# Attention stage: key-value product moved ahead of the routed rows' transposes, logits moved behind the output product

## The edit

On PE, the key-value product of a batch moves from the start of the next iteration to the end of its own, behind `tokens_T` and ahead of `rows_T`. The logits move behind the output product and stand directly ahead of the counts. `rows_T` of the second router uses PSUM banks 6 and 7 in place of 4 and 5. On ACT, the exponentials of K come ahead of `route_norm`, and the copy of the next batch's transposed tokens (`tokens_T_high`) comes between `route_norm` and `route_evacuate`. On DVE, the mask of the key-value product and the low halves of the next batch's tokens come at the iteration's end, ahead of `route_low`. Three waits and one `keep_warm` bank change with it.

```diff
@@ -344,7 +344,7 @@
             return xT_first if r < NBAT and r % 2 == 0 else [r_xT_hi[:, :, :], r_xT_lo[:, :, :]]
 
         def route_bank(r):
-            return 0 if r < NBAT and r % 2 == 0 else 4
+            return 6 if r >= NBAT else 4 if r % 2 else 0
 
         def route_idx(r):
             return idx_first[:, r, :] if r < NBAT else r_idx[r % 2]
@@ -706,14 +706,17 @@
                 nc.scalar.activation(qk2[:, c, :], ps[:, 4 + c, :], ACT.Square, scale=1.0 / W_SCALE,
                                      bias=qk_bias[:, c:c + 1]).then_inc(s_qk2, 1)
 
+            def tokens_T_high(n, h, r):
+                act.wait_ge(s_atp, n + 1)
+                if r >= 1:
+                    act.wait_ge(s_vps, n)
+                for k in range(KD):
+                    nc.scalar.copy(a_xT_hi[:, k, :], ps[:, k, :]).then_inc(s_axhi, 1)
+
             def attend(n, h, r):
                 early, late, placed = r < NBAT, 1 <= r <= NBAT, r >= 2
-                if early:
-                    act.wait_ge(s_atp, n + 1)
-                    if r >= 1:
-                        act.wait_ge(s_vps, n)
-                    for k in range(KD):
-                        nc.scalar.copy(a_xT_hi[:, k, :], ps[:, k, :]).then_inc(s_axhi, 1)
+                if r == 0:
+                    tokens_T_high(0, 0, 0)
                 if placed:
                     route_exp(NBAT + n - 2, h, NBAT + r - 2)
                 if early:
@@ -736,8 +739,6 @@
                             act.wait_ge(s_ops, n - 1)
                         nc.scalar.activation(qf[r % 2][:, c, :], ps[:, 4 + c, :], ACT.Exp,
                                              scale=1.0 / (W_SCALE * R_SCALE)).then_inc(s_f, 1)
-                if late:
-                    route_norm(NBAT + n - 1, h, NBAT + r - 1)
                 if early:
                     for i in range(2):
                         act.wait_ge(s_fps, 2 * KD * n + KD + i + 1)
@@ -745,6 +746,10 @@
                             act.wait_ge(s_kvps, n - 1)
                         nc.scalar.activation(kt[r % 2][:, 2 * i:2 * i + 2, :], tok_banks(6)[:, 2 * i:2 * i + 2, :],
                                              ACT.Exp, scale=1.0 / (W_SCALE * R_SCALE)).then_inc(s_kt, 1)
+                if late:
+                    route_norm(NBAT + n - 1, h, NBAT + r - 1)
+                if r < NBAT - 1:
+                    tokens_T_high(n + 1, h if r % 2 == 0 else h + 1, r + 1)
                 if late:
                     route_evacuate(NBAT + n - 1, h, NBAT + r - 1)
 
@@ -786,9 +791,7 @@
 
             def rows_T(n, h, r):
                 b = route_bank(r)
-                if r > NBAT:
-                    pe.wait_ge(s_rxlo, KD * n)
-                elif 2 <= r < NBAT:
+                if 2 <= r < NBAT:
                     pe.wait_ge(s_rxlo, KD * (n - 1))
                 for j in range(NJ):
                     pe.wait_ge(s_rxn, NJ * n + j + 1)
@@ -919,16 +922,6 @@
                 if r == 0:
                     keep_warm(7, WARM_X1[1])
                 if late:
-                    pe.wait_ge(s_kt, 2 * (b + 1))
-                    pe.wait_ge(s_v, b + 1)
-                    for m in range(KD):
-                        mm = product(ps[:, 2, m * P:(m + 1) * P],
-                                     [(kt[rb % 2][:, j, m * P:(m + 1) * P], vt[rb % 2][:, j, m * P:(m + 1) * P])
-                                      for j in range(NJ)])
-                    mm.then_inc(s_kvps, 1)
-                if placed:
-                    logits(NBAT + n - 2, h, NBAT + r - 2)
-                if late:
                     pe.wait_ge(s_kv, b + 1)
                     pe.wait_ge(s_f, KD * (b + 1))
                     for bank, first, blocks in OUT_BANKS:
@@ -940,6 +933,7 @@
                                                   start=True, stop=True)
                     mm.then_inc(s_ops, 1)
                 if placed:
+                    logits(NBAT + n - 2, h, NBAT + r - 2)
                     counts(NBAT + n - 2, h, NBAT + r - 2)
                 if early:
                     pe.wait_ge(s_axlo, KD * (n + 1))
@@ -1000,12 +994,21 @@
                         if j % 2 == 1:
                             mm.then_inc(s_fps, 1)
                 if r == NBAT:
-                    keep_warm(7, WARM_TAIL[2])
+                    keep_warm(5, WARM_TAIL[2])
+                    pe.wait_ge(s_rdl, NBAT + n - 1)
+                    pe.wait_ge(s_req, NBAT + n - 1)
+                    pe.wait_ge(s_rpm, NBAT + n - 1)
                 if r < NBAT - 1:
                     tokens_T(n + 1, h if r % 2 == 0 else h + 1, r + 1)
+                if early:
+                    pe.wait_ge(s_kt, 2 * (n + 1))
+                    pe.wait_ge(s_v, n + 1)
+                    for m in range(KD):
+                        mm = product(ps[:, 2, m * P:(m + 1) * P],
+                                     [(kt[r % 2][:, j, m * P:(m + 1) * P], vt[r % 2][:, j, m * P:(m + 1) * P])
+                                      for j in range(NJ)])
+                    mm.then_inc(s_kvps, 1)
                 if late:
-                    if early:
-                        pe.wait_ge(s_f, KD * (n + 1))
                     rows_T(NBAT + b, h, NBAT + rb)
 
             pe.wait_ge(s_const, N_CONST + 4)
@@ -1271,6 +1274,20 @@
                 nc.vector.scalar_tensor_tensor(out=qk_lo[:, c, :], in0=ps[:, 4 + c, :], scalar=qk_bias_up[:, c:c + 1],
                                                in1=qk_hi[:, c, :], op0=ALU.add, op1=ALU.subtract).then_inc(s_qk, 1)
 
+            def mask_kv(n, h, r):
+                dve.wait_ge(s_kvps, n + 1)
+                if r >= 1:
+                    dve.wait_ge(s_ops, n)
+                nc.vector.tensor_tensor(kv[:, :, 0:P], ps[:, 2, 0:D].rearrange("p (m e) -> p m e", e=P),
+                                        same_head[:, None, :].to_broadcast([P, KD, P]),
+                                        ALU.mult).then_inc(s_kv, 1)
+
+            def tokens_T_low(n, h, r):
+                for k in range(KD):
+                    dve.wait_ge(s_axhi, KD * n + k + 1)
+                    nc.vector.tensor_tensor(a_xT_lo[:, k, :], ps[:, k, :], a_xT_hi[:, k, :],
+                                            ALU.subtract).then_inc(s_axlo, 1)
+
             def attend(n, h, r):
                 early, late, placed = r < NBAT, 1 <= r <= NBAT, r >= 2
                 b, rb = n - 1, r - 1
@@ -1278,18 +1295,8 @@
                 hn = h if r % 2 == 0 else h + 1
                 if r == 0:
                     norm_stats(1, 0, 1)
-                if late:
-                    dve.wait_ge(s_kvps, b + 1)
-                    if rb >= 1:
-                        dve.wait_ge(s_ops, b)
-                    nc.vector.tensor_tensor(kv[:, :, 0:P], ps[:, 2, 0:D].rearrange("p (m e) -> p m e", e=P),
-                                            same_head[:, None, :].to_broadcast([P, KD, P]),
-                                            ALU.mult).then_inc(s_kv, 1)
-                if early:
-                    for k in range(KD):
-                        dve.wait_ge(s_axhi, KD * n + k + 1)
-                        nc.vector.tensor_tensor(a_xT_lo[:, k, :], ps[:, k, :], a_xT_hi[:, k, :],
-                                                ALU.subtract).then_inc(s_axlo, 1)
+                if r == 0:
+                    tokens_T_low(0, 0, 0)
                 if placed:
                     route_choose(NBAT + n - 2, h, NBAT + r - 2)
                     route_seen(NBAT + n - 2, h, NBAT + r - 2)
@@ -1353,6 +1360,11 @@
                     norm_stats(n + 2, h + 1, r + 2)
                 if late:
                     route_shift(NBAT + b, NBAT // 2 + hb, NBAT + rb)
+                if early:
+                    mask_kv(n, h, r)
+                if r < NBAT - 1:
+                    tokens_T_low(n + 1, hn, r + 1)
+                if late:
                     route_low(NBAT + b, NBAT // 2 + hb, NBAT + rb)
 
             dve.wait_ge(s_const, N_CONST + 4)
```

## What the kernel has to compute

```python
# x: 8 batches of 512 tokens of 256 values; 16 heads of 16
x = x + 0.5 * ffn(layernorm(x), wg, w1, b1, w2, b2)
x = x + attn(layernorm(x), Wq, bq, Wk, bk, Wv, bv, Wo, bo, R)
x = x + 0.5 * ffn(layernorm(x), wg, w1, b1, w2, b2)

def attn(x, ...):                              # per head
    q, k, v = x @ Wq.T + bq, x @ Wk.T + bk, x @ Wv.T + bv
    f = lambda t: exp((t / 4) @ R - 0.5 * sum((t / 4) ** 2))
    kv  = einsum('bhnd,bhne->bhde', f(k), v)
    z   = 1 / (sum(f(q)) + 1e-8)
    return (f(q) @ kv * z) @ Wo.T + bo

def ffn(tokens, ...):                          # 8 experts, 640 slots each
    gates = softmax(tokens @ wg)               # "logits" are tokens @ wg
    e     = argmax(gates)                      # a token's expert
    pos   = running count of tokens of expert e  # "counts"; kept while pos < 640
    return gates[e] * (relu(tokens @ w1[e] + b1[e]) @ w2[e] + b2[e])
```

## The kernel as it stood

| what | value |
|---|---|
| median of 3 runs | 799.38 us (798.48 to 800.12) |
| the profiled execution's own time | 799.69 us |
| its span in the trace | 797.6 us |
| busy in the span: PE, DVE, ACT, POOL | 89%, 65%, 48%, 34% |
| PE busy from 350 to 390 us, granted clock | 40.00 of 40 us, 1.00 |
| PE busy from 430 to 450 us, granted clock | 19.54 of 20 us, 1.00 |
| chain that ended last, by engine | PE 57%, DVE 20%, issue 8%, POOL 6%, ACT 4% |

### One profiled run, no edit

The page is one execution under the profiler, slowest core; times in us unless marked ns, Lnnn a source line. Parts: engine busy times, 40 slices in busy tenths (PEclk is TensorE's granted clock), DMA queues, the critical chain, the costliest instruction groups (busy, mean ns, idle before and its releaser), DMA issues.

```text
span 797.6 us, 15850 instructions
## 1 busy us (share of the span) xinstructions
PE 713.8 (89%) x5903; PEld 551.0 (69%) x5903; DVE 515.4 (65%) x1176; ACT 383.2 (48%) x616; POOL 272.0 (34%) x245
## 2 busy tenths in 40 slices
PE   3457799999999998999999999987999999999993
PEld 2343587787787776477877778653777777778873
DVE  5890467767767764457778676655666766876751
ACT  4640437545634741455555555522743753564450
POOL 4377223442451352100333213224052343244241
PEclk9658799999999999999999999997999999999997
DMA  9982995342342100701221011113122433333000
GB/s 306 331 283 106 312 341 174 109 145 88 105 158 72 39 28 27 264 28 54 80 81 43 26 53 34 54 54 112 62 88 82 143 106 96 109 106 120 8 1 1
DMA packets 63660, 88.25 MB, mean 111 GB/s; under 512 B 5485, under 2 KB 56049, under 8 KB 63416
## 3 DMA queue, kind: packets, MB, share of 16 engines
q1 hardware_dynamic: 56696, 74.05, 28.2%
q0 software_dynamic: 6912, 13.51, 4.9%
HBM read 59.20 MB, written 38.04 MB: 122 GB/s over the span
## 4 chain that ended last, share of the span: by engine, by line
PE 57%; DVE 20%; issue 8%; POOL 6%; ACT 4%; DMA 2%; SPq 0%; POOLq 0%; DVEq 0%; ACTq 0%
PE ps L869 18%; PE ps L883 18%; PE ps L888 9%; PE ps L777 8%; POOL routed L537 3%; DVE w_lo L1189 3%; DVE xs L1174 2%; DVE r_st L1038 2%; DVE arena L1203 1%; ACT r_xn_both L620 1%; DVE rows L1348 1%; PE ps L938 1%; ACT r_xn_both L676 1%; DVE arena L1310 1%; DVE a_st L1250 1%
## 5 line engine op out<-in xcount | busy, mean ns | idle before, releaser
L676 ACT ACTIVATE arena<-ps,b_cols 128x640 f16<-128x640 f32 x128 | 101.9, 796 | 198.0 <-PE ps L869 116.4
L1203 DVE TENSOR_TENSOR arena<-r_xn_both,arena 128x640 f16<-128x640 f32 x128 | 124.0, 983 | 67.6 <-ACT r_xn_both L676 67.6
L869 PE MATMUL ps<-xT_hi,w_hi 128*128 128x320 f16 x512 | 111.4, 299 | 0.3 <-DVE xT_lo L1197 0.3
L869 PE MATMUL ps<-xT_hi,w_lo 128*128 128x320 f16 x512 | 111.3, 299 | 0.0
L869 PE MATMUL ps<-xT_lo,w_hi 128*128 128x320 f16 x512 | 111.3, 299 | 0.0
L676 ACT ACTIVATE r_xn_both<-ps,b_cols 128x640 f32<-128x640 f32 x128 | 101.2, 791 | 0.0
L883 PE MATMUL ps<-w_hi,arena 128*128 128x256 f16 x640 | 83.0, 273 | 15.6 <-DVE w_lo L1189 13.0
L562 POOL DMA_INDIRECT x_rows<-y_rows,y_idx x40 | 41.0, 1025 | 153.1 <-DVE y_rows L1218 130.4
L562 POOL DMA_INDIRECT out_dram<-y_rows,y_idx x40 | 41.1, 1028 | 152.8 <-DVE y_rows L1218 129.6
L552 POOL TENSOR_SCALAR w_hi<-w_sb 128x1024 f16<-128x1024 f32 x32 | 88.6, 2798 | 0.3
L1212 DVE SCALAR_TENSOR_TENSOR y_b<-ps,b_sb 128x256 f32<-128x256 f32 x80 | 34.0, 425 | 78.8 <-PE ps L888 78.8
(11 more groups left out here) (166 smaller groups left out, 1314.2 us busy)
## 6 DMA issues: line engine op xcount, KB each, us to landing
w_sb<-in_L_ffn_w_dram SPq DMA_DIRECT2D x32, 1024.0 KB, 5.4
routed<-filler SPq DMA_DIRECT2D x2, 5200.0 KB, 29.0
xe<-routed SPq DMA_DIRECT2D x14, 650.0 KB, 4.3
rows_first<-in_L_attn_x_dram SPq DMA_DIRECT2D x8, 512.0 KB, 7.1
out_dram<-rows SPq DMA_DIRECT2D x8, 512.0 KB, 3.0
x<-x_rows SPq DMA_DIRECT2D x7, 512.0 KB, 3.9
b_sb<-in_L_ffn_b_dram SPq DMA_DIRECT2D x1, 1024.0 KB, 12.1
xe<-routed SPq DMA_DIRECT2D x2, 390.0 KB, 3.5
```

Source lines behind the costliest of these rows:

```text
L676: nc.scalar.activation(dst.rearrange("p (a t) -> p a t", a=2), ps[:, b:b + 2, 0:HALF], ACT.Relu, scale=H_SCALE / W_SCALE, bias=b1_cols[:, ...
L869: mm = nc.tensor.matmul(ps[:, b + a, 0:HALF], w_part[:, k, m * P:(m + 1) * P], x_part[:, k, a * HALF:(a + 1) * HALF], start=(k == 0 and i ...
L1203: nc.vector.tensor_tensor(hT_lo[:, m, :], h_full[:, m % 2, :], hT_hi[:, m, :], ALU.subtract).then_inc(s_hlo, 1)
```

## A guess before measuring

TensorE's instruction stream was taken to bound attention. Waits of 8.3 us for the choice and 2.1 us for the low halves, less 3.2 us saved, turned 799.4 into 806.6 us; it predicted 806.5 us, range 803.0 to 809.5 us.

## Timing with the edit

Run time went up by 2.0%.

| what | before | after |
|---|---|---|
| median | 799.75 us (798.48 to 801.96, 4 runs) | 816.22 us (814.78 to 816.61, 4 runs) |
| ratio after to before, 95% interval | | 1.020 (1.0173 to 1.0226) |
| profiled execution: its time, its span | 799.69, 797.6 us | 816.12, 814.3 us |
| chain that ended last, PE's share | 57% | 69% |

The change costs 16.5 us. PE's order at the turn from iteration 4 to 5, in the kernel after (timeline of PE; the row at 449.41 is the key-value product, 451.28 the routed rows' transposes, 452.15 the output product, 454.60 the first and 455.37 the last of the logits, 456.91 the counts). It answers to the earlier trace rows.

A forecast was written before the change was run, and what follows sets the result against it.

The forecast's parts named there:

- What bounds the stage: Attention stage: TensorE has hardly a gap, so an iteration ends with its instruction stream and only opened or closed gaps count.
- What the change opens: Counts directly behind the logits in iterations 2 to 8: TensorE waits for VectorE's whole choice, 7 x 1.18 = 8.3 us.
- The wait for the low halves: Ahead of the logits: TensorE waits an estimated 0.3 us for the low halves, seven times, 2.1 us.
- What it closes: Key-value product: its 0.40 us wait for the exponentials of K nearly vanishes in about eight iterations, saving 3.2 us.
- the sum of +7.2 us: Whole kernel: 8.3 + 2.1 - 3.2 = +7.2 us, so 799.4 becomes 806.6 us.
- The other side: VectorE has the choice ready before TensorE reaches the counts; only the saving stays, 796.2 us; chance of faster 0.06.

## Review

### Why the prediction was right in direction and too small by more than half

**Main cause.** The counts now follow the logits directly, and the output product no longer covers the choice that VectorE makes between them. So TensorE waits for VectorE in every iteration from 2 to 8, and this is paid twice: 8.5 to 9.5 us of waiting, and about 7.2 us more, 6.4 of them in four of iterations 2 to 7, because TensorE came out of the wait at half its clock. Measured: the change cost 16.5 us (816.22 against 799.75 us); with the wait filled by five unread products, and no shorter, the kernel took 809.03 us against 800.57, and the granted clock from 366 to 532 us was 1.00 in place of 0.96.

- *What bounds the stage.* The prediction said that PE's instruction stream sets the end of attention and only gaps in it count. Right: PE was busy 163.27 of 166 us before, and the waits that the change opened turned into time.
- *What the change opens.* It said that the counts, now directly behind the logits, would wait for the whole choice on DVE, 1.18 us seven times or 8.3 us, by the last iteration of the kernel before, where the two already stood together. Measured: 1.18 to 1.37 us, 8.6 us more in all. Right. With the logits' move done alone to the kernel before, the counts waited the same 9.8 us in total as in the full change, and the kernel took 815.24 us, of which 4.0 us were a wait of the output product that the full change does not have.
- *The wait for the low halves.* The prediction let the logits wait 0.3 us seven times, 2.1 us, for the low halves of the routed rows; measured 0.18 to 0.42 us in iterations 2 to 7 and 1.5 us in all.
- *What it closes.* It took the key-value product's wait for the exponentials of K, 0.40 us, as saved eight times, 3.2 us. This term was too large by 2.6 us. The kernel before had that wait three times, 1.3 us in all, and 0.7 us of it stayed at the end of the stage: 0.6 us were saved. One iteration's row had been taken for all.
- *The step that failed: the sum of +7.2 us has no term for the clock.* It priced every wait at its own length and took the products behind it to run as before ("the products themselves are the same before and after"). The same 24 query and key products took 7.00, 7.07, 6.70 and 7.09 us in four iterations where they had taken 5.3 to 5.4, since their first products stood 0.43 us apart in place of 0.21: 6.4 us in these four, and 7.2 us in all came back when the wait was filled. Without the clock the forecast was near: +8.5 us was measured with the wait filled. The range, up to 809.5 us, left the clock out altogether.

On this the Trainium skill, page "TensorE: Matmul & The Clock Gate", section "A second HAM failure mode: psum-queue depth-cycling", says of a kernel that cycles through PSUM banks that short idle times between groups of matmuls can make the clock go up and down, and that each time back costs throughput. This trace agrees, with gaps of 1.18 to 1.37 us and a granted clock of 0.91 from 390 to 410 us. The same page, section "Wait — 56ns, not 53.3ns?", gives 426.7 ns from start to start for 512 columns at the lower level and 215.7 ns at the upper; the rows here have 0.43 and 0.21 to 0.22 us.

- *The other side.* The prediction named as its rival a DVE that has the choice ready in time, at 796.2 us. The choice can begin only when the logits are there: in iteration 5 DVE had been idle for 1.28 us when they came, and the choice took 1.08 us from then (455.58 to 456.66 us) with nothing left on TensorE ahead of the counts. Less work for DVE beforehand could not have had it ready in time.

**Why no half of the change helps.** The kernel before has two chains through ACT and DVE that PE covers with one product each: transposes, low halves, logits behind the key-value product, and logits, choice, counts behind the output product. The new order moves the key-value product ahead of the first chain, so one product is left for two chains. With the logits put back ahead of the output product the counts waited no more, but the logits waited 2.0 to 2.2 us, and the kernel took 818.53 us. With the counts moved on behind the first of the query and key products, the third of them waited 0.9 to 1.1 us for the normalised output, which DVE makes after the choice, and the kernel took 809.08 us.

**What stays open.** In the changed kernel the clock fell in iterations 3, 4, 5 and 7 and not in 2 and 6, though the wait was 1.18 to 1.19 us in iterations 2, 4, 6 and 7 alike. With the logits moved alone, the same waits of 1.18 to 1.37 us behind the same logits brought it down in one of these six iterations. So the gap was needed for the fall, as the filled wait shows, but it was not enough. No run here shows what decides.

### What to carry to other kernels

Before a product is moved on an engine that has no gaps, ask which chain of the other engines it covers where it stands: here the key-value product and the output product each hid one, and 0.6 us of saved wait was bought with 10.1 us of new ones. Price a new wait on TensorE from a place in the profile where the same order already stands, and then look at the clock behind it: a gap of 1.2 to 1.4 us next to narrow products cost 1.3 to 1.7 us more in four of six iterations here, and in one of six when the logits alone were moved. Where a gap can't be avoided, products that nobody reads can keep the clock: here five of them in each of seven iterations gave 7.2 us back.

### What was not expected of the hardware

TensorE's granted clock fell to its lower level after waits of only 1.19 to 1.37 us that followed 0.8 us of 8-column products, though not after every one of them; in the kernel before, whose largest gap in iterations 2 to 7 was 0.41 us, it stayed at 1.00 from 366 to 532 us. Gaps of 0.92 to 1.09 us between 512-column products left it at 1.00 in one profiled execution.
